# A two-layer attention and mixture-of-experts kernel: another order of the score pairs, and some elementwise work on GpSimd

## The diff under test

`PAIRS` gives the units 10, 9, 9, 9, 8, 8, 0 and 0 pairs, where it gave 13, 8, 8, 8, 6, 8, 2 and 0. The third parts of batch 1 and the carried rows of both batches are made by GpSimd between its `parts` of the first units; third parts of batch 0 stay on VectorE. The turning of the maxima of units 1 and 2 comes after key tile 2 instead of 1. The value rows of batch 1 are made after key tile 0 of unit 0 instead of ahead of it. At the end of the first expert layer the shared expert's product and the score tile behind it come after expert 6 instead of before it, and in the second cross-attention two queries of batch 1 are made in other steps.

```diff
--- before.py
+++ after.py
@@ -259,8 +259,7 @@
 
         block = ctx.enter_context(nc.Block())
         units = [(b, g) for b in range(B) for g in range(HS // G4)]
-        PAIRS = [[(2, 2)] + [(2, 1)] * (QT - 1)] + [[(1, 1)] * QT] * 3 + [[(1, 1), (1, 1), (1, 0), (1, 0)], [(1, 1)] * QT,
-                                                         [(1, 0), (1, 0), (0, 0), (0, 0)], [(0, 0)] * QT]
+        PAIRS = [[(2, 2), (2, 1), (1, 1), (1, 0)]] + [[(2, 1)] + [(1, 1)] * 3] * 3 + [[(1, 1)] * QT] * 2 + [[(0, 0)] * QT] * 2
         UPS = {(len(units) - 2, 3): (0, 0), (len(units) - 1, 0): (0, 1),
                (len(units) - 1, 1): (1, 0), (len(units) - 1, 2): (1, 1)}
         PARKS = (3, 4)
@@ -519,8 +518,10 @@
                     step(a, t)
                     if t == 2:
                         xt(2, 1, "T")
-                    if 3 <= t < 7:
+                    if 3 <= t < 6:
                         query(a, 1, t - 3)
+                    if t == 5:
+                        query(a, 1, 3)
                 last_step(a)
                 value_rows(0)
 
@@ -663,6 +664,7 @@
                         scores(xa[1], 0)
                         query(xa[1], 0, 2, "K")
                         query(xa[1], 0, 3, "K")
+                    if e == 6:
                         shared(1)
                         scores(xa[1], 1)
 
@@ -779,7 +781,6 @@
                 warm("W", 3)
                 queries_keys(1)
                 score_pair()
-                value_rows(1)
                 for u in range(len(uu)):
                     b, g = uu[u]
                     if g == 0:
@@ -809,12 +810,14 @@
                                 values(u, kt - 1, j // 2)
                             if j == 1 and (u, kt) in UPS and kt:
                                 up1_half(*UPS[u, kt])
-                        if kt == 1 and u + 1 < len(uu):
+                        if kt == (2 if u < 2 else 1) and u + 1 < len(uu):
                             maxima(u + 1)
                         if u and g == 0 and kt == 2:
                             row_outT(b - 1)
                         if u and g == 0 and kt == 3:
                             row_project(b - 1)
+                        if u == 0 and kt == 0:
+                            value_rows(1)
                         if u == 0:
                             warm("W", 4)
                         for _ in range(PAIRS[u][kt][1]):
@@ -1165,14 +1168,6 @@
                     ins = V.tensor_scalar(xh[:, b, q, :], src[:, b, q, :], mv[:, b, q, 0:1], r[:, b, q:q + 1],
                                           ALU.subtract, ALU.mult)
                 ins.then_inc(xh_ready, 1)
-
-            def carried(b):
-
-                dve.wait_ge(carry_ready, b + 1)
-                for q in range(QT):
-                    ins = V.tensor_scalar(y[:, b, q, :], x[:, b, q, :], mv[:, b, q, 0:1], rstd[:, b, q:q + 1],
-                                          ALU.subtract, ALU.mult)
-                ins.then_inc(y_ready, 1)
 
             def context_rows(a, what, cs):
                 for c in cs:
@@ -1333,13 +1328,13 @@
                         remainders(0)
                     step(a, t)
                     if t == 0:
-                        expert(1, E - 1)
+                        expert(1, E - 1, ("dn", 0, 1))
                         taken(dve, ("dx", 1, E - 1))
                         statistics(2, 1)
                     if t == 1:
                         normalise(2, 1)
-                    if 3 <= t < 7 and t % 2 == 0:
-                        query(a, 1, t - 3)
+                    if t in (4, 5):
+                        query(a, 1, 2 * t - 7)
                     if t == 9:
                         normalise(3, 0)
                     if t == 13:
@@ -1466,15 +1461,15 @@
                 taken(dve, ("dn", 0, 0))
                 statistics(2, 0)
                 for e in range(E - 1):
-                    expert(1, e, ("dn", 0, 1) if e == 6 else None)
+                    expert(1, e)
                     if e == 1:
                         normalise(2, 0)
                     if e == 5:
                         maxima(xa[1], 0)
                         query(xa[1], 0, 3)
-                        downs(0, 1, ("dx", 1, 5))
-                        maxima(xa[1], 1)
-                        divide(xa[1], 0)
+                divide(xa[1], 0)
+                downs(0, 1, ("dx", 1, E - 2))
+                maxima(xa[1], 1)
 
             def ffn1_first(u, kt):
                 u -= len(units) - 2
@@ -1519,6 +1514,7 @@
                 def row_project(b):
                     ps = filled(dve, ("sproj", b))
                     row = y[:, b, :, :].rearrange("p q d -> p (q d)")
+                    dve.wait_ge(y_ready, b + 1)
                     tt(row, ps[:, 0:S], row, ALU.add).then_inc(freed(("sproj", b)), 1)
                     taken(dve, ("sproj", b))
                     statistics(4, b)
@@ -1536,13 +1532,7 @@
                             back(u - 1)
                         if u and g == 0 and kt == 3:
                             row_project(b - 1)
-                        if u == 0 and kt == 1:
-                            third_parts(1)
                         pair_maxima(PAIRS[u][kt][1])
-                        if u == 1 and kt == 2:
-                            carried(0)
-                        if u == 5 and kt == 2:
-                            carried(1)
                         if u == len(uu) - 2 and kt == 0:
                             normalise(4, 0)
                         ffn1_first(u, kt)
@@ -1665,11 +1655,32 @@
                 seq(G.tensor_tensor(r, m, hi, ALU.subtract))
                 G.tensor_copy(lo, r).then_inc(mp_ready, 1)
 
+            def third_parts(b):
+
+                taken(pool, ("qk", b))
+                for i in range(2):
+                    pool.wait_ge(rounded[i], 2 * b + 2)
+                    pool.wait_ge(parked[i], 16 * PARKS[i] * b)
+                    G.tensor_tensor(qk[i][2], qkr[:, i, :], qk[i][1], ALU.subtract).then_inc(thirds[i], 1)
+
+            def carried(b):
+
+                pool.wait_ge(carry_ready, b + 1)
+                for q in range(QT):
+                    ins = G.tensor_scalar(y[:, b, q, :], x[:, b, q, :], mv[:, b, q, 0:1], rstd[:, b, q:q + 1],
+                                          ALU.subtract, ALU.mult)
+                ins.then_inc(y_ready, 1)
+
             norm(3, 0)
             norm(3, 1)
             pool.wait_ge(carry_ready, B)
             per = len(units) // B
-            for u in range(per + 2):
+            parts(0)
+            third_parts(1)
+            parts(1)
+            for b in range(B):
+                carried(b)
+            for u in range(2, per + 2):
                 parts(u)
             norm(4, 0)
             for u in range(per + 2, B * per):
```

## What the kernel has to compute

```python
x = x + cross_attention0(layernorm(x), ctx)   # 16 heads of 64, 154 keys, masked
x = x + experts0(layernorm(x))                # 8 experts, the best 2 weighted, and a shared one
x = x + cross_attention1(layernorm(x), ctx)   # 8 heads of 64
# last sublayer, its input x already normalised
x1 = layernorm(x)
xn = layernorm(x1) * g1 + b1
q, k, v = (heads16(xn @ W) for W in (Wq, Wk, Wv))      # 16 heads of 8
attn = softmax(q @ k.T / sqrt(8))                      # 512 x 512 for each head
x2 = x1 + (attn @ v) @ Wo
xn2 = layernorm(x2) * g2 + b2
x = x + x2 + top2_experts(xn2)                # 8 experts of 64
```

## The kernel as it stood

| | us |
|---|---|
| median of 3 runs | 383.66 |
| lowest, highest | 381.51, 384.52 |
| profiled execution | 383.85 |
| its span | 382.1 |
| PE busy | 353.6 (93%) |
| DVE busy | 274.9 (72%) |
| ACT busy | 241.6 (63%) |
| POOL busy | 52.4 (14%) |

### One profiled run, no edit

The page is one execution under the profiler, slowest core; times in us unless marked ns, Lnnn a source line. Parts: engine busy times, 40 slices in busy tenths (PEclk is TensorE's granted clock), DMA queues, the critical chain, the costliest instruction groups (busy, mean ns, idle before and its releaser), DMA issues.

```text
span 382.1 us, 7619 instructions
## 1 busy us (share of the span) xinstructions
PE 353.6 (93%) x2737; PEld 223.3 (58%) x2737; DVE 274.9 (72%) x843; ACT 241.6 (63%) x700; POOL 52.4 (14%) x91
## 2 busy tenths in 40 slices
PE   7889999999999999999799999979889999899995
PEld 2456877777888667787676876322323343333645
DVE  1476988787978553795987887977899979742452
ACT  2357787676878657426575872164789988877130
POOL 3000462001100020011183202000000001100110
PEclk9999999999999999999999999998999999999997
DMA  7950000000000000000000037043130000000010
GB/s 173 288 133 1 2 2 1 2 1 2 3 1 2 3 0 2 0 3 0 1 3 2 0 115 202 18 138 91 21 86 3 2 3 3 3 1 2 0 29 27
DMA packets 15172, 13.03 MB, mean 34 GB/s; under 512 B 3040, under 2 KB 13503, under 8 KB 15135
## 3 DMA queue, kind: packets, MB, share of 16 engines
q1 hardware_dynamic: 14286, 11.51, 11.7%
q10 hardware_dynamic: 849, 1.04, 1.1%
HBM read 8.80 MB, written 3.67 MB: 33 GB/s over the span
## 4 chain that ended last, share of the span: by engine, by line
PE 65%; DVE 25%; ACT 5%; issue 2%; DMA 1%; ACTq 0%; POOL 0%; DVEq 0%; POOLq 0%
DVE mx L1504 8%; PE pC L441 8%; PE pC L737 7%; PE pS L409 5%; PE pT L418 5%; PE pT L394 4%; PE pS L544 3%; PE pS L381 3%; DVE prob L1251 3%; PE pS L623 2%; PE pS L724 2%; PE pT L368 2%; ACT R L1103 2%; DVE prob L1230 2%; PE pC L451 2%
## 5 line engine op out<-in xcount | busy, mean ns | idle before, releaser
L1504 DVE TENSOR_REDUCE mx<-pS 128x2 f32<-128x1024 f32 x64 | 74.3, 1216 | 7.4 <-PE pS L724 7.2
L919 ACT ACTIVATE prob<-prob,nm 128x154 f32<-128x154 f32 x128 | 52.6, 413 | 4.6 <-DVE nm L1230 4.5
L1103 ACT ACTIVATE R<-pT 128x512 f32<-128x512 f32 x84 | 47.9, 599 | 11.1 <-PE pT L792 10.0
L441 PE MATMUL pC<-space,turned 128*128 128x128 f32 x384 | 50.7, 275 | 0.0
L441 PEld LDWEIGHTS pC<-space,turned 128*128 128x128 f32 x384 | 46.8, 192 | 1.0 <-issue 1.0
L932 ACT COPY turned<-pT 128x512 f32<-128x512 f32 x48 | 28.1, 586 | 25.1 <-PE pT L418 24.9
L737 PE MATMUL pC<-R,space 128*32 128x256 f32 x512 | 41.6, 398 | 1.9 <-ACT prob L1083 1.7
L1251 DVE TENSOR_TENSOR prob<-prob,rz 128x616 f32<-128x616 f32 x48 | 39.5, 823 | 1.6
L409 PE MATMUL pS<-space,R 64*128 64x154 f32 x384 | 37.6, 314 | 2.6 <-DVE R L1199 2.6
L1230 DVE CUSTOM_DVE_ANT_0 prob<-pS,maskb 128x154 f32<-128x154 f32 x128 | 32.9, 313 | 8.4 <-PE pS L409 8.0
L418 PE MATMUL pT<-ident,prob 128*128 128x128 f32 x192 | 31.3, 285 | 6.2 <-DVE prob L1251 3.3
(11 more groups left out here) (234 smaller groups left out, 602.3 us busy)
## 6 DMA issues: line engine op xcount, KB each, us to landing
parts_scratch<-space SPq DMA_DIRECT2D x6, 256.0 KB, 2.4
space<-parts_scratch SPq DMA_DIRECT2D x8, 192.0 KB, 4.0
space<-parts_scratch SPq DMA_DIRECT2D x4, 288.0 KB, 5.5
parts_scratch<-space SPq DMA_DIRECT2D x2, 384.0 KB, 2.6
parts_scratch<-space SPq DMA_DIRECT2D x6, 128.0 KB, 1.7
x<-in_x_dram SPq DMA_DIRECT2D x2, 256.0 KB, 6.7
space<-in_L_xattn_Wq_dram ACTq DMA_DIRECT2D x2, 256.0 KB, 7.8
space<-in_L_xattn_Wo_dram SPq DMA_DIRECT2D x1, 512.0 KB, 10.0
```

The source lines that it names most:

```text
L441: last = mm(ps[:, 0:D], turned[:, k % 3, j * P:(j + 1) * P], a.VO[:, b, g, j, :], start=(g == 0 and j == 0), stop=False, skip_group_check= ...
L919: last = A.activation(p, p, ACT.Exp, bias=nm[:, k % 4, j:j + 1], scale=-1.0, accum_out=z[:, k % 4, j:j + 1])
L1103: A.activation(PT[:, 4 * kt + j, :], ps[:, :], ACT.Exp, scale=SSCALE)\
L1504: V.tensor_reduce(mx[:, u % 2, k // 2, j:j + 2], ps[:, :].rearrange("p (i k) -> p i k", i=2), AX.X, ALU.max).then_inc(freed(("ss", u, k)), 1)
```

## A guess before measuring

VectorE was taken to set the pace in self-attention until about 331 us, experts and PE to bound the work after the sixth interval. 383.7 - 3.6 - 0.9 + 1.1 was written as 380.1, taken as 380.3 us; range 377.5 to 384.0 us.

## Timing with the edit

The kernel now needs 0.71% more time.

The kernel became slower: 384.93 us median of 16 runs (382.26 to 387.31) against 381.47 us for the kernel before (median of 16, 379.95 to 384.52). The ratio is 1.0071, with a 95% interval of 1.0047 to 1.0096. The profiled execution took 386.5 us, its span was 384.7 us. Every ratio is to runs of the kernel before that were taken together with it: their median was 381.47 us for this result, 383.04 us for experiments 1 to 4 and 382.12 us for 5 and 6. So times of different groups are compared by their ratios.

A forecast was written before the change was run, and what follows sets the result against it.

The forecast's parts named there:

- GpSimd is nearly idle there and has time for all of it: Self-attention: GpSimd can finish the third parts and carried rows, 3.5 us of VectorE work, before the results are wanted.
- The first interval, -3.6 us: Self-attention up to the first copy back: two pairs and the third parts fewer on VectorE, -3.6 us.
- The other intervals: +0.1, +1.2, 0, +0.8, -2.1 us: Second to sixth intervals between copies back in self-attention: changes from moved pairs and carried rows leaving VectorE.
- The floor under the sixth: Sixth interval of self-attention: PE's 10.14 us less two score pairs leaves a floor near 9.3 us, from 11.40 us.
- The seventh: After the sixth interval: experts and PE bound the work, so nothing changes.
- 0.9 us from filling VectorE's wait for the shared expert: First feed-forward's end: expert 6 put ahead of the shared expert's product fills about 0.9 of VectorE's 1.55 us idle.
- 1.1 us for the late rows of maxima: Units 1 and 2: maxima turned one key tile later, copy and DMA must fit some 2.7 us; 1.1 us charged.
- The strongest way to a loss: Self-attention: maxima rows 2 us or more late at both units, GpSimd's long operations delaying small ones; 385 us.

The follow-up runs named there:

- experiments 1 to 4: Changed kernel with value rows put back, 0.9916; kernel before with value rows alone moved, 1.0109; changed kernel with offload undone, 1.0146, or maxima turned as before, 1.0050.
- 5 and 6: Changed kernel with TensorE's value rows behind the two score pairs, 0.9981; changed kernel without the four fillers after key tile 0 of unit 0, 1.0039.

## Looking back

### Why the prediction was wrong

The prediction was 380.3 us, from a gain of 4.5 us less 1.1 us for late maxima; measured was a loss of 0.71% (384.93 us, 382.26 to 387.31), above the range that ended at 384.0 us. (The sum as written, 383.7 - 3.6 - 0.9 + 1.1, is 380.3 and not 380.1 us.) **The main cause is a part of the change that the prediction never priced: the value rows of batch 1, moved from ahead of unit 0 to behind its first key tile.** With them alone put back the changed kernel took 379.58 us, 0.9916 of the kernel before (383.04 us next to it; 0.9886 to 0.9946), where the whole change gave 1.0071 (1.0047 to 1.0096): the move costs about 1.5%, 5.9 us by the two ratios. Moved alone in the kernel before, it cost 1.09% (0.69 to 1.49%), about 4.2 us.

How the move costs that much:

- *Order.* The value rows are eight matmuls, 1.16 us in all. They leave a place where TensorE has to wait in any case (1.37 us in the changed kernel, for a VectorE step that follows the roundings of the queries and keys), and go ahead of the score pairs that VectorE needs next. They first wait 1.17 us for a PSUM bank that an exponential holds. VectorE then stands still for 3.50 us, where it had none of this before. With the matmuls behind those pairs, the ratio fell to 0.9981 (0.9950 to 1.0013), though the granted clock around them was as low as in the changed kernel, 0.87 from 246 to 272 us.
- *Clock.* TensorE was busy 1.03 of 4.30 us just before, against 3.83 of 5.90 us in the kernel before. Then part of its work ran at 1.2 instead of 2.4 GHz (0.79 granted on the mean from 252.4 to 260.5 us, 0.77 from 260.5 to 268): the value rows and the four filler matmuls (they compute nothing that is used) took 1.64 and 1.91 us, where 1.16 and 1.04 us were seen at full clock, and the fillers of the next key tile 1.89 us. The Trainium skill, TensorE: Matmul & The Clock Gate, section "What's actually happening", says that the gate follows how busy TensorE has recently been; the trace agrees. The kernel before falls to the lower clock too, a little later (0.82 granted from 258 to 267 us), so not all of this is new. In the profiled execution with the value rows put back it did not fall there at all, though TensorE was busy for only 4.19 of 7.00 us at the start of unit 0, much as in the kernel before (4.49 of 7.30 us); why it fell in one and not in the other is not shown.

How much of the 5.9 us is order and how much clock was not split exactly. The run with the matmuls behind the pairs got back 0.9% of about 1.5%, and still had the low clock; in the profiles it got back 2.5 of 5.1 us in the first stretch of self-attention. Taking out the four fillers, which shortens the path but adds idle time, gave 0.3% with overlapping intervals. ScalarE's copy of the value rows moved too, and its share was not measured.

The steps of the prediction, one by one:

- *"GpSimd is nearly idle there and has time for all of it."* Right. The third parts took 2.27 us and the carried rows 6.25 us on GpSimd, and in the profile no engine waits for them; with both back on VectorE the kernel took 387.7 us, 0.75% more by the ratios, about 2.9 us where 3.5 us of work had moved. The Trainium skill, GPSIMD Engine Reference, section "3.1 Elementwise — side-by-side cycle accounting", has a two-input addition of 2048 f32 elements 1.96 times slower there than on VectorE; here, for a subtraction of 512, it was 2.27 to 1.28 us, 1.8 times.
- *The first interval, -3.6 us.* The prediction cut self-attention into intervals that end where VectorE begins to copy back a unit's result. The first is the step that failed: +1.3 us in the traces (25.33 to 26.64 us). It counted the pairs and third parts that leave, and took the place of the value rows as neutral. With the value rows put back the interval was 21.51 us, -3.8 us, near what was counted; 0.35 us of it is that VectorE waited less for score pairs (3.07 against 3.42 us), in a profile in which the clock didn't fall.
- *The other intervals: +0.1, +1.2, 0, +0.8, -2.1 us.* Measured +0.5, +1.0, 0.0, +1.2 and -1.1 us. The floor under the sixth was set too low: with five pairs it took 9.96 us and not 9.3, with TensorE busy for 9.36 us and ScalarE for 9.33 us of 10.00. And it was counted from 11.40 us, a window wider than the interval itself, 11.09 us. The seventh, taken as unchanged, gave 0.4 us. From the last copy back to the end the profile of the kernel before has 26.6 us and that of the changed kernel 24.9 us, but this is spread between executions: the kernel before with only the value rows moved has 24.9 us too, and the changed kernel with the work back on VectorE 26.5 us.
- *0.9 us from filling VectorE's wait for the shared expert, at the end of the first expert layer.* Missed. The wait shrank from 1.55 to 0.19 us, but the score tile came later and a wait of 1.01 us for the next one opened. From the first row maxima of the second cross-attention to the next layer norm it was 10.06 us before and 10.08 after. A gain of 0.9 us came further on, in the second cross-attention, where queries had moved: 35.73 us before, 34.82 us in the profile with the value rows put back. It wasn't tried alone. Of the six profiles with the moved queries, four have 34.8 us and two, the changed kernel's own among them, 35.7 us, at a granted clock of 0.95 in that stretch.
- *1.1 us for the late rows of maxima.* Right in kind, too large: unit 2 waited for the DMA and VectorE lost 0.55 us, and the second interval grew by 0.5 us where 0.1 was counted; turning the maxima earlier again changed the time by nothing that could be measured (ratio 1.0050 against 1.0071, intervals overlapping). The landing time came from transfers of 128 KB, 1.7 us; those of the maxima are 2 KB each, and the last took 1.49 us.

The errors outside the failed step nearly cancelled, so the kernel without the value rows' move landed where the sum did, which is in part luck: a ratio of 0.9916, and 380.3 us is 0.9911 of the 383.7 us that the sum began with. The strongest way to a loss, 385 us through late maxima and a busy GpSimd, named a time that came true and a cause that did not.

### What to carry to other kernels

Price every line that changes its place in the order of the bottleneck's feeder, also one that adds no work. TensorE was not the limit here, but only two PSUM tiles for score pairs lie between it and VectorE, and what it put ahead of the next pair showed as a hole of 3.50 us in VectorE's work. A wait that such a line brings with it can cost once more if the clock falls. When a change of several parts comes out wrong, put back the part nobody counted before doubting those that were counted.

### What the runs showed of the hardware

- The four normalising operations with a scalar for each partition (128x128, f32) took 0.28 us each on VectorE (1.11 us for four) and 0.78 us on GpSimd (6.25 us for eight), 2.8 times as long. The Trainium skill, GPSIMD Engine Reference, section "4.1 Engine selection", calls one-input operations there roughly line-rate; for this one the measurement says otherwise.
- Matmuls put in only to keep TensorE busy are not free on a path: at the lower clock four of them took 1.91 us against 1.04 us, ahead of the next score pairs. With these four left out, VectorE's first hole was 2.23 us and not 3.50, and the next 3.13 and not 2.51.
- Single profiles mislead on the size of an effect. The spans of the changed kernel and of the one with the value rows put back differ by 8.1 us (384.7 and 376.6), their medians by 5.4 and their ratios by 5.9 us; 3.0 us of the 8.1 had built up ahead of the stretch that differs.
